# Two heads share each values product, and ScalarE scales units 7 to 13

### What does this kernel compute?

```python
q = rotary(rmsnorm(x @ w_q + b_q, qn_w))            # 16 heads of 128
kv = (x @ w_down + b_down) @ w_up + b_up            # 4 groups of keys and values
k, v = rotary(rmsnorm(kv_keys, kn_w)), kv_values
s = tanh(q @ k.T / sqrt(128) / 30) * 30 - slope[head] * distance + mask_of_64_chosen_keys
y = softmax(s) @ v
y = y * sigmoid(y @ gate_w[head] + gate_b[head])
x = layernorm(x + y @ w_o + b_o)
h = gelu(x @ ternary(w1).T + b1)
x = layernorm(x + h @ ternary(w2).T + b2)           # x is (4, 512, 256), h has 1024 columns
```

### Which lines change?

The probabilities of two neighbouring heads, which share a key/value group, are stored interleaved in steps of 64 queries. One product now takes 64 queries of both heads, so a call makes two blocks of 64 positions for two heads: three products in even calls and seven in odd ones. The results of both calls are read by the gates through a strided view. Both rows of the layer biases are used unsplit, in plain float32 products of one row of ones; the residual of the second layer is added by VectorE into the accumulator. The scales of units 7 to 13 move to ScalarE, and so does the bfloat16 copy of the identity. The sign of the norm row is set by VectorE ahead of one spreading product. The clearing of the probabilities by GpSimd is gone. The second accumulator of the feed-forward layer moves from bank 7 to bank 5, and the orders of all engines and of the input transfers are changed.

```diff
...
-        pr = sb("probs", [P, 2, CW])
+        pr = sb("probs", [P, 2, 2 * DW])
         D = sb("distance", [P, DW])
...
+        H_BANKS = (2, 3, 6, 7)
+        f_ps = (ps[:, 4, 0:DIM], ps[:, 5, 0:DIM])
...
+        def prob_tile(pair, kt, i):
+            at = 2 * (DCOL[kt] + STEP * (i - kt))
+            return pr[:, pair % 2, at:at + 2 * STEP]
+        def probs_of_head(s):
+            return pr[:, s // 2 % 2, :].rearrange("p (k a c) -> p k a c", a=2, c=STEP)[:, :, s % 2, :]
+        def y_of_head(s):
+            return yn[:, s // 2 % 2, :].rearrange("p (i a c) -> p i a c", a=2, c=STEP)[:, :, s % 2, :]
+        def steps(ap):
+            return ap.rearrange("p (i c) -> p i c", c=STEP)
...
-                mm(own(norm_ps), ones[0:1, :], own(nrow), True, True)
-                for w in range(2):
-                    for c in range(2):
-                        m = mm(partner(norm_ps, c, w), (minus_ones, ones)[c][0:1, :], partner(nrow, c, w), True, True)
-                m.then_inc(norm_spread, 1)
+                pe.wait_ge(norm_signed, 1)
+                mm(norm_ps, ones[0:1, :], nrow[:], True, True).then_inc(norm_spread, 1)
...
-            def values(s):
-                g = s // GROUP
-                pe.wait_ge(probs_done, s + 1)
-                if s == 0:
+            def values(n):
+                p, g = n // 2, 2 * (n // 2) // GROUP
+                pe.wait_ge(probs_done, 2 * p + 2)
+                if n == 0:
                     pe.wait_ge(D_done, NQT)
                     pe.wait_ge(v_ready, NT)
-                if s == 1:
+                if n == 1:
                     pe.wait_ge(copied, NU - 1 - DIRECT)
...
-                    o = ps[:, Y_BANKS[s % 2], (HD + 1) * j:(HD + 1) * (j + 1)]
-                    last = STRIDE * (j + 1) - 1
-                    for kt in range(last + 1):
-                        q = query_col(kt, P * j)
-                        m = mm(o, pr[:, s % 2, q:q + P], V[:, kt, g, :], kt == 0, kt == last)
+                pe.wait_ge(yq_done, n - 1 if n >= 1 else 0)
+                for j in range(2):
+                    i = 2 * (n % 2) + j
+                    o = ps[:, Y_BANKS[n % 2], (HD + 1) * j:(HD + 1) * (j + 1)]
+                    for kt in range(i + 1):
+                        m = mm(o, prob_tile(p, kt, i), V[:, kt, g, :], kt == 0, kt == i)
                 for i in range(2):
...
-            def turn_y(s):
-                pe.wait_ge(yq_done, s + 1)
-                if s == 0:
+            def turn_y(n):
+                pe.wait_ge(yq_done, n + 1)
+                if n == 0:
                     pe.wait_ge(kq_lo, 1)
-                pe.wait_ge(gt_done, min(s, Z_ALONE))
-                pe.wait_ge(yn_done, s)
...
-                pe.wait_ge(yn_done, s + 1)
+                pe.wait_ge(yn_done, 2 * (s // 2) + 2)
...
+                mm(steps(z_psum(s)), gw[:, s, :], y_of_head(s), True, True).then_inc(gate_mm, 1)
...
-                    pe.wait_ge(layer_bias_lo, 1)
+                    pe.wait_ge(layer_bias_in, 16)
                     pe.wait_ge(res_placed, 1)
-                    mm(o_ps.rearrange("p (j d) -> p j d", j=NQT), onesr[:],
-                       brow[:, 0:DIM].unsqueeze(1).broadcast_to([P, NQT, DIM]), False, False)
...
             def layer_bias(j):
-                if j == 0:
-                    pe.wait_ge(yq_done, HEADS)
-                mm(f_ps[j], onesr[:], brow[:, DIM:2 * DIM], True, False)
-            def second_residual(j):
-                mm(f_ps[j], ident, x1[:, j, :], False, False)
+                pe.wait_ge((yq_done, yn_done)[j], HEADS)
+                mm(f_ps[j], ones[0:1, :], brow[:, DIM:2 * DIM], True, False).then_inc(bias_spread, 1)
...
                 pe.wait_ge(hlo_done, g + 1)
+                if g == 0:
...
             warm_up(15)
             norm_rows()
+            project_first()
             latent(0)
             latent(1)
-            project_first()
...
+            scores(2)
             turn(6)
+            scores(3)
             values(0)
-            scores(3)
+            turn(7)
+            values(1)
             turn_y(0)
-            values(1)
-            gate(0)
-            turn(7)
-            values(2)
+            pair_scores(4)
             turn_y(1)
             turn(8)
-            pair_scores(4)
+            values(2)
...
             tail_bridge(12)
+            turn_x1()
             layer_bias(0)
-            turn_x1()
             layer_bias(1)
-            second_residual(0)
-            second_residual(1)
...
             def exps(s):
                 act.wait_ge(biased_done, s + 1)
-                if s == 0:
-                    act.wait_ge(setup_pool, 2)
-                if s >= 2:
-                    act.wait_ge(pv_done, s - 1)
-                nc.scalar.activation(live(pr[:, s % 2, :]), halves(capped_head(s)), ACT.Exp, scale=SOFTCAP).then_inc(probs_done, 1)
-            def store_y(s):
-                act.wait_ge(yt_done, s + 1)
-                if s >= 2:
-                    act.wait_ge(gate_mm, s - 1)
-                    act.wait_ge(yg_done, s - 1)
-                nc.scalar.activation(yn[:, s % 2, :], yT_ps, ACT.Copy).then_inc(yn_done, 1)
+                if s >= 4:
+                    act.wait_ge(pv_done, 2 * (s // 2) - 2)
+                nc.scalar.activation(probs_of_head(s), capped_head(s), ACT.Exp, scale=SOFTCAP).then_inc(probs_done, 1)
+            def store_y(n):
+                act.wait_ge(yt_done, n + 1)
+                if n >= 4:
+                    act.wait_ge(gate_mm, 2 * (n // 2) - 2)
+                    act.wait_ge(yg_done, 2 * (n // 2) - 2)
+                nc.scalar.activation(yn[:, n // 2 % 2, TQ * (n % 2):TQ * (n % 2 + 1)], yT_ps, ACT.Copy).then_inc(yn_done, 1)
...
+            def bf16_identity():
+                act.wait_ge(eye_in, 16)
+                nc.scalar.activation(identb[:], ident, ACT.Copy).then_inc(ident_narrow, 1)
...
             def warm_gelu():
+                act.wait_ge(gt_done, HEADS)
                 nc.scalar.activation(warm[:], ones[:, 0:1], ACT.Gelu)
...
+            measure(12)
+            scale_unit(7)
+            measure(13)
             softcap(2)
-            measure(12)
+            store_unit(6)
             exps(0)
+            exps(1)
+            softcap(3)
             copy_unit(12)
-            store_unit(6)
-            exps(1)
-            measure(13)
-            halve_gate_bias()
+            copy_unit(13)
+            store_unit(7)
+            exps(2)
...
+            def second_residual(j):
+                dve.wait_ge(x1_done[j], 1)
+                dve.wait_ge(bias_spread, j + 1)
+                nc.vector.tensor_tensor(f_ps[j], f_ps[j], x1[:, j, :], ALU.add).then_inc(res_added, 1)
...
             gated(15)
+            ternary(5)
             statistics(0, 0)
             statistics(0, 1)
             deviation(0, 0)
             deviation(0, 1)
+            ternary(6)
             normalised(0, 0)
             normalised(0, 1)
             ternary(7)
             turned_low(0)
             turned_low(1)
+            second_residual(0)
+            second_residual(1)
             hidden_high(0)
             hidden_low(0)
...
-            rotated_sum(pool, nc.gpsimd, 6)
             group_root(8)
+            group_root(11)
             rotated_sum(pool, nc.gpsimd, 8)
-            unit_scaled(pool, nc.gpsimd, 8)
             rotated_sum(pool, nc.gpsimd, 9)
-            unit_scaled(pool, nc.gpsimd, 9)
-            group_root(11)
             rotated_sum(pool, nc.gpsimd, 10)
-            unit_scaled(pool, nc.gpsimd, 10)
             rotated_sum(pool, nc.gpsimd, 11)
-            unit_scaled(pool, nc.gpsimd, 11)
             rotated_sum(pool, nc.gpsimd, 12)
-            unit_scaled(pool, nc.gpsimd, 12)
             rotated_sum(pool, nc.gpsimd, 13)
...
```

More of the change, by code:

```diff
@@ L544, in store @@
                 sp.dma_start(out[P * j:P * (j + 1), :], y[:, j, :]).then_inc(y_out, 16)
+            queries()
+            key_trig()
+            x_half(0)
             x_half(1)
             row_trig()
[L548 to L551, removed]
             first_up_weights()
             wq_rest(1)
+            identity()
             up_weights()
-            identity()
+            wq_rest(3)
             wq_rest(2)
             causal()
+            distance()
+            layer_rows()
+            off_diagonal()
+            gate_weights()
             out_weights()
-            wq_rest(3)
-            distance()
-            off_diagonal()
+            residual_rows()
             wq_rest(4)
-            gate_weights()
             ffn_weights()
-            residual_rows()
             store(0)
@@ L755, in values @@
                 for i in range(2):
-                    if s == MEAN_AT[i]:
+                    if n == MEAN_AT[i]:
                         pe.wait_ge(fabs_done, 2 * i + 2)
-                        for n in range(2):
```

(208 more changed lines are left out.)

212 lines of the change are left out of this document (78 added, 134 removed).

### What did one profiled run look like?

The page is one execution under the profiler, slowest core; times in us unless marked ns, Lnnn a source line. Parts: engine busy times, 40 slices in busy tenths (PEclk is TensorE's granted clock), DMA queues, the critical chain, the costliest instruction groups (busy, mean ns, idle before and its releaser), DMA issues.

```text
span 123.8 us, 2311 instructions; the slowest of 8 cores (122.2 to 123.8 us)
## 1 busy us (share of the span) xinstructions
PE 116.9 (94%) x723; PEld 98.0 (79%) x723; DVE 93.5 (76%) x237; ACT 76.8 (62%) x230; POOL 64.1 (52%) x67
## 2 busy tenths in 40 slices
PE   6999899999999997999999999999999999999960
PEld 6994664476665596999999999998999988799950
DVE  2006697999999999889799988688758535486972
ACT  0912896499989687984787865596456332626500
POOL 8784578999958993899748044260313100030021
PEclk9999999999999999999999999999999999999999
DMA  3889998980000059800000000000000000000002
GB/s 101 180 205 249 366 367 279 310 318 40 0 0 3 0 177 283 301 9 0 0 5 0 0 3 0 5 0 0 0 0 0 5 0 0 0 0 5 3 0 85
DMA packets 3630, 10.21 MB, mean 82 GB/s; under 512 B 929, under 2 KB 1761, under 8 KB 3106
## 3 DMA queue, kind: packets, MB, share of 16 engines
q1 hardware_dynamic: 3184, 10.03, 26.4%
q10 hardware_dynamic: 434, 0.03, 0.2%
HBM read 9.79 MB, written 0.26 MB: 81 GB/s over the span
## 4 chain that ended last, share of the span: by engine, by line
PE 76%; DMA 7%; DVE 7%; SPq 3%; issue 2%; ACT 2%; POOLq 0%; POOL 0%; DVEq 0%
PE psum L573 68%; DMA x_queries_T_and_w_q<-in_x_wq 7%; PE psum L685 4%; PE psum L772 3%; DVE softcapped L1388 2%; SPq L498 1%; DVE distance L1379 1%; SPq L488 1%; DVE rotated L475 1%; ACT squares L1007 1%; DVE rotation_terms L442 1%; DVE rotation_terms L456 1%; DVE qT_hi_lo L1393 0%; DVE kT_hi_lo L1393 0%; POOLq L141 0%
## 5 line engine op out<-in xcount | busy, mean ns | idle before, releaser
L573 PE MATMUL psum<-V_and_twos,probs 128*128 128x129 f32 x192 | 24.1, 276 | 0.3 <-ACT probs L1077 0.3
L573 PEld LDWEIGHTS psum<-V_and_twos,probs 128*128 128x128 f32 x192 | 23.2, 192 | 0.9 <-ACT probs L1077 0.5
L467 POOL TENSOR_TENSOR rotated<-rotation_terms 128x512 f32<-128x512 f32 (+1 forms) x11 | 14.5, 1317 | 11.4 <-PE psum L685 5.7
L1388 DVE SCALAR_TENSOR_TENSOR softcapped<-distance,softcapped 128x640 f32<-128x640 f32 x16 | 16.3, 1036 | 0.1
L573 PE MATMUL psum<-x_queries_T_and_w_q 128*128 128x512 f32 (+2 forms) x40 | 15.8, 518 | 0.3 <-DMA x_queries_T_and_w_q<-in_x_wq 0.3
L573 PE MATMUL psum<-w_o,y_gated 128*128 128x256 f32 x64 | 15.7, 381 | 0.1
L1700 POOL TENSOR_SCALAR rope_tables<-x_queries_T_and_w_q,w_half_scale 128x512 f32<-128x512 f32 x4 | 7.3, 1824 | 15.8 <-DVE ternary_weights L1417 7.0
L1007 ACT ACTIVATE squares<-psum 128x128 bf16<-128x128 f32 x48 | 13.1, 325 | 3.0 <-PE psum L573 2.8
L1077 ACT ACTIVATE probs<-softcapped 128x640 f32<-128x640 f32 x16 | 11.8, 739 | 4.3 <-DVE softcapped L1388 4.0
L1704 POOL TENSOR_TENSOR ln_rstd<-ln_var,minus_half 128x1 f32<-128x1 f32 x4 | 2.2, 559 | 22.5 <-DVE ln_var L1459 22.5
L573 PEld LDWEIGHTS psum<-w_o,y_gated 128*128 128x128 f32 x64 | 11.6, 190 | 1.8 <-DVE y_gated L1439 0.5
(11 more groups left out here) (113 smaller groups left out, 252.5 us busy)
## 6 DMA issues: line engine op xcount, KB each, us to landing
w_o<-in_w_o SPq DMA_DIRECT2D x1, 2048.0 KB, 14.1
x_queries_T_and_w_q<-in_w SPq DMA_DIRECT2D x2, 1024.0 KB, 8.2
x_queries_T_and_w_q<-in_x_wq SPq DMA_DIRECT2D x3, 512.0 KB, 15.0
gate_w<-in_gate_w SPq DMA_DIRECT2D x1, 1024.0 KB, 17.8
x_queries_T_and_w_q<-in_x_wq SPq DMA_DIRECT2D x2, 384.0 KB, 8.2
x_keys_T_and_w_down<-in_x_down SPq DMA_DIRECT2D x2, 288.0 KB, 5.0
distance<-in_dist SPq DMA_DIRECT2D x1, 320.0 KB, 15.1
gate_w<-in_trig SPq DMA_DIRECT2D x1, 256.0 KB, 8.1
```

Source lines behind the costliest of these rows:

```text
L467: ops.tensor_tensor(s, rot[:, i % 2, 0, 0:HD * n], rot[:, i % 2, 1, 0:HD * n], ALU.add).then_inc(added[i], 1)
L573: return pe.matmul(o, lhsT, rhs, start=start, stop=stop, skip_group_check=True)
L1388: nc.vector.scalar_tensor_tensor(v, D[:].rearrange("p (k c) -> p k c", c=STEP), -slope(s) / SOFTCAP, v, ALU.mult, ALU.add).then_inc(biased ...
```

### How fast was the old version?

| what | value |
|---|---|
| time, median of 3 | 125.59 us (125.54 to 125.61) |
| the profiled execution's own time | 125.9 us |
| its span on the slowest core | 123.8 us (all cores 122.2 to 123.8) |
| TensorE matmul busy | 116.9 us, 94%, 723 instructions |
| VectorE busy | 93.5 us, 76%, 237 instructions |
| ScalarE busy | 76.8 us, 62%, 230 instructions |
| GpSimd busy | 64.1 us, 52%, 67 instructions |
| chain that ended last | TensorE 76%, DMA 7%, VectorE 7% |

### Faster or slower?

New time over old: 0.987, so faster.

The kernel takes 123.97 us in the median (123.6 to 124.43) against 125.6 us (125.54 to 125.75): ratio 0.987, 95% interval 0.9834 to 0.9906. That is 1.6 us faster, where 3.3 us had been forecast. The profiled execution took 123.6 us, with a span of 121.6 us. It is the fastest of its four, and the one profiled before took longer (125.9 us) than the median of its kernel, so the two spans lie 2.2 us apart and the two medians 1.6 us.

What follows compares the result with a forecast made beforehand. The prediction took TensorE, without gaps from 50 to 80 us, as the bound. From 125.6 us it took 4.2 net TensorE relief and 0.3 for the opening, added 1.2 for ScalarE waits: about 122.3 us, range 120.5 to 124.4.

Steps and rivals of the forecast that it cites:

- waits of TensorE on a ScalarE: Attention: 28 added scales nearly fill ScalarE, which must also serve exponentials for two heads; TensorE's waits give back about 1.2 us.
- counted as 1.0 us of gain: Tail: the second layer's residual leaves TensorE, which was to relieve it of 1.0 us.
- plain in place of rounded products: Layer-bias rows on TensorE: two of 256 columns cost about 1.0 us, the one of 512 doubles from 0.5; 0.8 us added.
- Some tenths: Opening: earlier query weights and one spreading product in place of five save some tenths, entered as 0.3 us.
- the values term: Values products on TensorE: 12 per pair of heads become 10, 192 records become 160, 32 x 0.126 saves 4.0 us.

### Why 1.6 us came and not 3.3

**The main cause of the gain is the shared products, on a TensorE that sets the pace.** Ten products for a pair of heads in place of twelve take 32 instructions off TensorE. With one product of each call issued twice, so that these come back and nothing else changes, the kernel took 127.38 us against 123.97 us: sharing is worth 3.4 us. With the products for one head each again, in the changed order, it took 127.09 us, which gives 3.1 us. On the attention stage, from the transposes of the mask to the last output product, both runs show 3.3 us. The forecast had 4.0 us for it. It divided the busy time of the group, 24.1 us, by its 192 records, 0.126 us; what counts is the interval from one start to the next, 0.111 us, since neighbouring products overlap. At that interval 32 instructions are 3.6 us. Against the runs' 3.1 to 3.4 us the term was over-sized by 0.6 us or more.

**The scales on ScalarE did not take it back.** The forecast gave 1.2 us to waits of TensorE on a ScalarE filled by 28 more scales (a scale multiplies 128 columns of a unit by their row norms, and a unit is up to four such blocks of queries or keys). Their price was right, 11.0 us for 34, or 0.32 us each, and ScalarE is busy for 28.98 of 30 us from 50 to 80 us, yet TensorE kept 10.00 in 10 us. These are TensorE's waits of over 0.15 us in the attention stage (total us, times, longest), before and after:

```profile
PE psum L685 <- DVE qT_hi_lo L1393: 0.7, 1, 0.7
PE psum L573 <- ACT probs L1077: 0.3, 1, 0.3
```

```profile
PE psum L584 <- ACT probs L1072: 0.4, 1, 0.4
PE psum L584 <- ACT softcapped L1053: 0.4, 1, 0.4
PE psum L584 <- DVE y_gated L1437: 0.2, 1, 0.2
```

Those on ScalarE grew by 0.5 us, all of it ahead of 45 us, and the sum stayed at about 1 us. The wait for the probabilities belongs to the sharing, since it is gone with the products for one head each. With the scales of units 8 to 12 back on GpSimd both waits on ScalarE were still there, and the kernel took 126.71 us, 2.7 us more. No run moves the scales of units 7 and 13 back to VectorE. The scales on ScalarE don't cost the gain; in this order they are what keeps it, because GpSimd's scales hold up VectorE: a rotation product of VectorE took 1.52 us beside one and 0.68 us alone. Here the reasoning of the forecast failed: it counted each engine's busy share and not what two engines do to each other. The Trainium skill, GPSIMD Engine Reference, section 8 (Key points), says that GpSimd shares its SBUF interfaces with VectorE and that they contend where a VectorE instruction has two inputs in SBUF, among other cases. The trace agrees: the rotation products and the distance terms, which were held for 0.4 to 1.1 us, each read two SBUF tensors.

**The residual on TensorE was free, and was counted as 1.0 us of gain.** The residual of the second layer was two products of TensorE, and the forecast took their 1.0 us of busy time as won. Before the change they stood where TensorE had to wait anyway. This is the kernel before, the residual, VectorE's last ternary weights and the first product that needs them:

```profile
110.60 0.75 DVE L1417 SCALAR_TENSOR_TENSOR ternary_weights<-x_queries_T_and_w_q,w_half_scale,rope_tables 128x512 fp32r<-128x512 f32 x1
110.61 1.02 PE L573 MATMUL psum<-x_keys_T_and_w_down,constants 128*128 128x256 f32 x4
...
111.40 2.96 PEld L573 LDWEIGHTS psum<-qT_hi_lo,ternary_weights 128*128 128x128 f32 x24 [0.16 <-DVE ternary_weights L1417]
```

The weights were ready at 111.35 us, and TensorE went on at 111.40 us. So without the residual TensorE could have gone on 0.05 us earlier at most; this is read from the trace, and no run took the residual out of the old order. The turn-over, from the last output product to the first feed-forward product, grew by 0.42 us instead. The change set one of VectorE's ternary products between the variance and the first normalised rows, which makes the last ternary weights 0.17 us later against the fill products (4.18 to 4.35 us, from 111.35 - 107.17 and 108.92 - 104.57), and the plain bias rows now run until after that. With these rows in the rounded format again (123.57 us) the turn-over was 0.24 us shorter, and they ended it no more. With the residual put back on TensorE in the changed kernel (125.22 us), where no such wait covers it any longer, the turn-over was 0.77 us longer on all eight cores. That the residual leaves TensorE is thus right for the new order and wrong as a saving against the old one.

**The bias rows cost part of what was forecast.** 0.8 us had been set down for plain in place of rounded products. From start to start, the row of the output costs 0.7 us more than before, and the two of the feed-forward layer together 0.7 us. With all three in the rounded format again 0.28 us came back in the attention stage and 0.24 us in the turn-over, 0.5 us in all; the rest didn't shorten the run.

**The opening ended no earlier.** Some tenths had been expected from earlier query weights and from one spreading product in place of five. The mask is transposed at 39.8 us on average over the cores, 39.4 us before, with more work done by then: the projection of unit 13, about 2.0 us, now stands ahead of it, and one head's scores, about 1.3 us, behind it. TensorE waits 0.7 us for the latent rows, where it waited 0.3 us for query weights. So the opening is no loss in itself, but what it won went into work taken over from the attention stage.

Taken together, the change without the shared products, with 12 per pair as before, took 127.09 us, 1.5 us slower than the kernel before, and the sharing brought 3.1 to 3.4 us against that. Of the 1.5 us, 0.4 us lie in the turn-over, 0.7 us in the attention stage (67.71 against 66.97 us) and some 0.4 us in the opening. In the attention stage the output's bias row accounts for about 0.3 us. The trace shows one more term there: from start to start, the 64 output products take 14.7 us in place of 14.2 us, in the changed kernel as well. Waits do not explain the remainder of this stage, since they are about 1 us before and after the change, and 0.6 us in the run with products for one head each. Why these intervals grew, and what else the new order costs, no run takes apart.

The direction and the reason for it, a TensorE without gaps, were right. The steps that failed are the 1.0 us for a residual that cost nothing, the values term (3.4 us at most, not 4.0), and the growth of the turn-over and of the rest of the new order, which the forecast did not have. The 1.2 us for waits on ScalarE was wrong too: about 0.5 us of such waits came, and the scales were not shown to cause them. It kept the forecast from missing by more, and that was luck, since about 1 us of other costs, in the turn-over, the output products and the opening, took its place.

### What carries over to other kernels?

Price a removed instruction by the interval between starts in its group, not by the group's busy time over its count, and count it as a gain only if no wait for another engine stands right behind it. Where a tuned kernel has work on GpSimd, ask what it does to VectorE: moving it to a ScalarE that becomes full was worth 2.7 us in the new order, although GpSimd had been the freer of the two; in the old order no run tried it. Whether a product falls into a wait can be read off the timeline, by what the next instruction waits for, before anything is built.

### What did the runs show of the hardware?

An instruction of VectorE with two SBUF inputs can be held for about as long as a GpSimd instruction in progress still runs: 0.81 us became 1.89 us for a distance term, 0.68 us became 1.58 us for a rotation product. Which of the two began first decides. In the kernel before, 11 of the 16 distance terms overlap GpSimd. The 5 that began while a sum or a scale of GpSimd over 512 columns was under way took 1.2 to 1.9 us. Four began 0.16 to 0.18 us ahead of a 512-column instruction of GpSimd and took 0.82 us; then GpSimd's was the longer one, 1.79 us for a sum in place of 1.27, and 2.1 us in place of 1.56 for a step of the ternary weights. The other two began beside GpSimd's work on 12 columns of row norms, and were not held, though one of those instructions ran for 2.7 us.

The hold makes equal cores unequal. In the run with the residual on TensorE three of eight cores met it at 45 us and their attention stage was 1.1 us longer than on the other five; in the run with the bias products ahead of the transposes it was two others. Tenths of a microsecond in the start of GpSimd's sum decide it. An effect below 1 us on the slowest core is better read from a stage on a core that was not held.
